# The last attention's first maximum ahead of its values, and a wait before three weight subtractions on GpSimd

### Which function is being tuned?

```python
def _L2_ffn_ref(hidden_states, gate_w, Wg, Wu, Wd, Sg, Su, Sd):
    ...
    logits = x @ gate_w
    top_v, top_i = jax.lax.top_k(logits, K)
    top_p = jax.nn.softmax(top_v, axis=-1)
    combine = jnp.zeros((T, E), x.dtype).at[jnp.arange(T)[:, None], top_i].add(top_p)
    g = jnp.einsum('th,ehi->tei', x, Wg)
    u = jnp.einsum('th,ehi->tei', x, Wu)
    d = jnp.einsum('tei,eih->teh', jax.nn.silu(g) * u, Wd)
    expert_out = jnp.einsum('te,teh->th', combine, d)
    shared = jax.nn.silu(x @ Sg) * (x @ Su) @ Sd
    return (expert_out + shared).reshape(b, s, h)

def _L3_attn_ref(hidden_states, Wq, bq, Wk, bk, Wv, bv):
    ...
    scores = jnp.einsum('bngh,bmgh->bnmg', q, k) / scale
    probs = jax.nn.softmax(scores, axis=-1)
    ctx = jnp.einsum('bnmg,bmgh->bngh', probs, v).reshape(b, n, d)
    return ctx
```

### What does the change do?

In GpSimd's program, ahead of the lower part 5 of the third FFN, a wait for the shares of step 0 (VectorE's second `shares` increment). In VectorE's last attention, `maximum` is called ahead of `values`, in the first step and when the second begins.

```diff
             if l == "f2":
                 for n in range(3, len(SPLIT["a2"])):
+                    if n == 5:
+                        pool.wait_ge(*W(s, "shares", 0, 2, 2))
                     lower_part("a2", n)
...
             first_pairs(TAIL3 // 2, PAIRS3)
+            maximum(0, 0)
             values(0)
-            maximum(0, 0)
             for i in range(STEPS):
...
                 resid(i, 0)
                 if more:
+                    maximum(i + 1, 0)
                     values(i + 1)
-                    maximum(i + 1, 0)
                 else:
```

### What does the profiler show before the change?

The page is one execution under the profiler, slowest core; times in us unless marked ns, Lnnn a source line. Parts: engine busy times, 40 slices in busy tenths (PEclk is TensorE's granted clock), DMA queues, the critical chain, the costliest instruction groups (busy, mean ns, idle before and its releaser), DMA issues.

```text
span 751.6 us, 11214 instructions; the slowest of 8 cores (737.0 to 751.6 us)
## 1 busy us (share of the span) xinstructions
PE 619.8 (82%) x3718; PEld 445.1 (59%) x3718; DVE 438.8 (58%) x903; ACT 379.1 (50%) x704; POOL 282.5 (38%) x255
## 2 busy tenths in 40 slices
PE   4899979999799987776999999958585388998970
PEld 3566547877566533453677667536364277897860
DVE  4877745151678722258666666879889634333432
ACT  3577777362487662453565455657432034443430
POOL 4056641100000003334666367305886804315004
PEclk9899999999599886796999999969997579999995
DMA  2131410000000017000000000191000111111001
GB/s 65 44 104 30 113 29 1 1 0 1 1 3 2 3 42 204 0 1 0 1 1 0 1 1 1 56 314 32 1 5 0 47 39 39 55 39 43 19 24 54
DMA packets 36664, 26.60 MB, mean 35 GB/s; under 512 B 4801, under 2 KB 34802, under 8 KB 36610
## 3 DMA queue, kind: packets, MB, share of 16 engines
q1 hardware_dynamic: 35586, 23.79, 11.3%
q0 software_dynamic: 1024, 2.10, 0.9%
HBM read 20.25 MB, written 5.51 MB: 34 GB/s over the span
## 4 chain that ended last, share of the span: by engine, by line
PE 61%; DVE 14%; POOL 7%; ACT 6%; issue 6%; DMA 2%; another core or an unknown queue 2%; SPq 0%; POOLq 0%; DVEq 0%; ACTq 0%
PE banks L1503 10%; PE banks L1536 6%; PE banks L1991 5%; PE banks L1783 5%; PE banks L1360 5%; PE banks L1413 4%; PE banks L1372 3%; PE banks L1396 2%; PE banks L1967 2%; DVE neg_max L2150 2%; POOL early_r L707 2%; PE banks L2013 2%; ACT early L917 2%; POOL mid L833 2%
## 5 line engine op out<-in xcount | busy, mean ns | idle before, releaser
L2150 DVE TENSOR_REDUCE neg_max<-banks 128x4 f32<-128x1024 f32 x64 | 78.3, 1224 | 29.9 <-PE banks L1372 21.3
L819 POOL TENSOR_TENSOR early<-early 128x512 f32<-128x512 f32 (+1 forms) x48 | 71.4, 1511 | 53.1 <-DVE early L2407 30.8
L1503 PE MATMUL banks<-xTr,early_r 128*128 128x512 f32 (+1 forms) x304 | 80.4, 409 | 4.7 <-DVE early L2407 4.7
L1503 PEld LDWEIGHTS banks<-xTr,early_r 128*128 128x128 f32 (+1 forms) x304 | 54.9, 186 | 24.0 <-DVE early L2407 5.2
L917 ACT ACTIVATE early<-banks 128x1024 f32<-128x1024 f32 x64 | 64.9, 1014 | 5.5 <-PE banks L1396 5.0
L2414 DVE TENSOR_TENSOR early_r<-early,wg_upper 128x512 fp32r<-128x512 f32 (+2 forms) x52 | 44.1, 854 | 35.4 <-ACT wg_upper L1153 35.4
L1360 PE MATMUL banks<-xT,aug 128*128 128x256 f32 x192 | 57.0, 427 | 3.5 <-DVE early L2127 2.3
L1372 PE MATMUL banks<-k_p,q_p 64*128 64x256 f32 (+1 forms) x256 | 35.6, 359 | 13.3 <-DVE neg_max L2150 9.6
L688 POOL TENSOR_TENSOR rstd<-mv,epsc 128x2 f32<-128x2 f32 x8 | 1.7, 214 | 115.2 <-DVE mv L2179 115.2
L1360 PEld LDWEIGHTS banks<-xT,aug 128*128 128x128 f32 x192 | 36.6, 210 | 11.0 <-DVE early L2127 3.2
L1372 PEld LDWEIGHTS banks<-k_p,q_p 64*128 64x128 f32 (+1 forms) x256 | 21.7, 207 | 35.5 <-issue 16.3
(11 more groups left out here) (302 smaller groups left out, 1612.6 us busy)
## 6 DMA issues: line engine op xcount, KB each, us to landing
early<-in_L_ffn_h_wT SPq DMA_DIRECT2D x8, 256.0 KB, 2.9
early<-in_L_ffn_W SPq DMA_DIRECT2D x2, 1024.0 KB, 8.9
early<-in_L_ffn_Wg SPq DMA_DIRECT2D x2, 1024.0 KB, 14.6
early<-in_L_ffn_Wl SPq DMA_DIRECT2D x2, 1024.0 KB, 12.7
sorted<-max SPq DMA_DIRECT2D x2, 960.0 KB, 6.9
aug<-sorted SPq DMA_DIRECT2D x6, 320.0 KB, 3.8
result<-mid SPq DMA_DIRECT2D x30, 64.0 KB, 1.5
mid<-in_L_ffn_Wg SPq DMA_DIRECT2D x1, 1408.0 KB, 9.4
```

Source lines behind the costliest of these rows:

```text
L819: pool.tensor_tensor(h, h, share2[0:n, j % 2, :], op=ALU.mult).then_inc(s["scaled"], 1)
L1503: ins = pe.matmul(to, w[a], x[:, b, :], start=(k == 0), stop=(k == 2))
L2150: dve.tensor_reduce(neg_max[:, g % 2, :, 2 * pair:2 * pair + 2].rearrange("p q b -> p b q"), banks[:, 2:4, :].rearrange("p b (q n) -> p b ...
```

### What were the times without the change?

| | |
|---|---|
| median of 3 runs | 749.43 us |
| lowest and highest | 748.2 and 757.07 us |
| the profiled execution's own time | 753.62 us |
| its span, slowest core (others 737.0 to 747.4) | 751.6 us |
| PE busy | 619.8 us (82%) |
| DVE busy | 438.8 us (58%) |
| ACT busy | 379.1 us (50%) |
| POOL busy | 282.5 us (38%) |
| chain that ended last | PE 61%, DVE 14%, POOL 7%, ACT 6%, issue 6% |

### What was predicted before the run?

The prediction took VectorE's wait for GpSimd, in the third FFN and at the last attention's memsets, as the limit. 4 + 2.4 = 6.4 us off 749.43 gave 743.0 us, range 739 to 748.5.

### What happened to the run time?

New time over old: 0.9922, so faster.

The kernel takes 745.95 us (median of 20 runs, 741.89 to 788.14) where the kernel before takes 750.75 (20 runs); the ratio is 0.9922, interval 0.9901 to 0.9943, so 4.3 to 7.4 us are gained, 5.86 in the middle. The ratio leaves out the long runs of both kernels (up to 788 and 807 us); in the two of the changed kernel the cores of one die ran at a granted clock of 0.78 to 0.86.

What follows compares the result with a forecast made beforehand.

Steps and rivals of the forecast that it cites:

- The main cause in the FFN: Third FFN: VectorE's router multiply of 7.28 us waits for GpSimd's three subtractions; moving them brings the shares about 7.1 us earlier.
- either branch: Third FFN's first down product: some 2 us earlier if VectorE waits for all three moved subtractions, about 6 if it gets between.
- The step that failed: Third FFN: moved subtractions can hold VectorE's hidden subtractions; the down weights themselves are needed later, after the next expert's products.
- The term that was mis-sized: Third FFN: 4 us gained from the moved wait, taken between some 2 and about 6.
- The attention's term: Last attention, first step: maximum ahead of the values held by GpSimd's memsets; subtraction and next scores 2.4 us earlier.
- the second swap: Last attention, second step: values move behind the subtraction, where VectorE has slack before the layer norm; about 0.
- The strongest way to the other side: Third FFN: VectorE's hidden subtractions held for all three GpSimd instructions and the expert multiplies queued behind; gain eaten, 751 us.

### Why was the prediction right?

The kernel got faster for two reasons: a small multiply of the router no longer stands for 7.28 us beside GpSimd's three weight subtractions, and the last attention's first maximum no longer waits for a memset. The sum was forecast as 4 us in the third FFN and 2.4 in the last attention, 743.0 us; 745.95 was measured, a gain of 5.86 us (4.3 to 7.4) against 6.4. (The forecast started from 749.43, the median of three runs; that of 20 is 750.75.) The direction and the range hold. One term was over-sized, and the way to it missed a step. Times called after the start are counted, on each core, from GpSimd's pair of 128x128 weight subtractions that stands just ahead of the three.

- **The main cause in the FFN was named rightly.** GpSimd's three weight subtractions held a 128x32 multiply of the router on VectorE, and the chain behind it. With the wait, that multiply takes 0.38 us instead of 7.28 on every core. With the subtractions cut to an eighth of their elements, in their old place, it takes 0.43: their length was what held it. The Trainium skill says under "SBUF — State Buffer", section "Who interferes with whom", that a VectorE instruction with two inputs in SBUF contends with a GpSimd instruction that reads SBUF, and that whoever issues first has the shared ports for its whole instruction. The trace agrees on which instructions can be held: the multiply and VectorE's subtractions of the hidden values' lower parts read twice from SBUF; a product that reads PSUM ran in 0.68 us beside the same GpSimd work. It differs on who waits and how long. Before the change VectorE waited for all three instructions, not one. In the changed kernel VectorE's first subtraction, 0.44 us behind the start of GpSimd's, took its usual 0.68 us, and GpSimd's 3.34 instead of about 2.3.
- **Held for one, not three.** The forecast left open whether VectorE would be held again for all three subtractions in their new place (2 us gained) or get in between (6), and took 4, the middle. The 2 us do not follow from its rows either: a first hidden subtraction done at 354.8 instead of 355.92 us gains 1.1. VectorE was held once, 2.18 us instead of 0.68. The first down product came 17.5 to 17.9 us after the start on seven cores before and 8.9 on seven after: 8.6 to 9.0 us earlier, more than either branch. The branches left out TensorE's clock: before the change it came out of the stall at a low one (0.61 from 354.7 to 359.3 us on core 1), and its 12 up products there took 4.67 us, and 2.99 after. Nor did the hold delay that product: TensorE was in its up products until 344.86 us on core 1, and the first matmul that reads what was held till 345.46 stands at 346.92.
- **The step that failed: the loss was looked for at the wrong wait.** The forecast said that the moved subtractions cost only through VectorE, since their weights are needed later. They cost 3.75 us through GpSimd's own order: the multiplies by the shares stand behind them, ScalarE waited 4.93 us for the first, and TensorE 2.21 us for ScalarE. Up to TensorE's product that spreads the third expert's share, which comes 21.6 us after the start, 4.6 to 5.0 us were left on seven cores, near the 4 of the forecast; that is luck, since the forecast had too little gained ahead of this point and nothing lost to the queue. With the subtractions cut to an eighth that product comes after 17.85 us; the difference is the 3.75. The idle time is not the whole of it: behind it, on core 1, the 15 matmuls up to that product take 5.64 us (352.50 to 358.14) at a low clock, and 4.06 (350.05 to 354.11) with the subtractions cut. Busy time per window with the granted clock third from the end, the changed kernel first, then the cut one:

```profile
352.50:355.20 2.70, 2.70 (x7) 1.51 (x8) 2.70 (x3) 2.08 (x4) 2.70 (x3) 0.57 0.00 0
```

```profile
350.00:351.40 1.40, 1.40 (x7) 0.99 (x6) 1.40 (x1) 1.24 (x3) 1.40 (x2) 1.00 0.00 0
```

  Putting one of the three behind the multiplies showed both prices at once: ScalarE's wait fell to 2.58 us, but TensorE then waited 1.90 us for the late weights, and that product came later still, 22.1 to 22.8 us after the start.
- **The term that was mis-sized: 4 us, of which 2.5 are left at the FFN's end.** From the start to the first memset of the last attention the eight cores take 147.0 us in the mean instead of 149.5. The rest is given back at a lower granted clock of TensorE. The same view for core 1 before and core 1 after, at the second step's first up products:

```profile
424.00:432.00 8.00, 8.00 (x33) 5.72 (x33) 5.48 (x14) 3.91 (x7) 7.14 (x6) 1.00 0.00 1
```

```profile
414.00:425.00 11.00, 11.00 (x33) 7.59 (x31) 5.41 (x15) 3.40 (x7) 7.30 (x6) 0.69 0.01 2
```

  There 33 matmuls take 8 us at the full 2.4 GHz and 11 where part of the window is at 1.2. Before, three cores run this stretch at the full clock and five lose about 1.6 us there; after, every core loses about 3.2 us: five take 11.7 us between two share products that stand 8.6 us apart at the full clock, and three take 10.2 there and lose another 1.6 us in the first step. Before the change the clock was low where TensorE waited for the router anyway: 0.50 from 350 to 355 us on core 1, where it was busy for 2.44 of 5 us. That the clock takes about 2.2 us in the mean (3.2 after less three times 0 and five times 1.6 before) is read from one trace of each kernel, and it is no fixed price: with the wait alone, so with the same FFN, five cores lost 3.2 us, two 1.6 and one none (it took 143.3 us over the whole stretch), and with the subtractions cut, so without the queue, seven lost 3.2 and one none. Why it falls on a core is open.
- **The attention's term was right.** 2.4 us were forecast from the maximum that no longer waits for the memsets; 2.25 were won at the second scores (7.3 to 5.05 us after the memset), with the swaps alone as with both halves, and at the subtractions of the last FFN's weights 2.5 in the mean with both (2.3 alone).
- **Nothing from the second swap, as forecast.** The values move behind the subtraction there, into VectorE's slack: the layer norm still waits for GpSimd's weight subtractions, 13.75 us after their start before and after, and behind it only 0.1 us is gained up to the second step's layer norm. This swap was not run apart from the first. The chain of after has GpSimd's three instructions and then the layer norm's root, with no VectorE work between:

```profile
524.31 13.48 POOL early_r L707 x3
538.02 1.02 POOL rstd L682
```

- **The strongest way to the other side** was that VectorE would be held for the three subtractions and for the multiplies queued behind them, which would eat the whole gain (751 us). It named the queue, but put its price on VectorE; what was paid, 3.75 us of 8.4 to 8.8, was paid by ScalarE and TensorE waiting for the late multiplies.

In short: the gain is the router's chain set free from GpSimd's subtractions, 8.4 to 8.8 us (some 1.7 of them TensorE's clock behind the stall), less 3.75 for the same subtractions in their new place, less about 2.2 that TensorE's clock takes later, plus 2.5 in the attention. With the wait alone the stretch from the start to the layer norm of the last attention's second step took 3.1 us less, with the swaps alone 2.0, with both 5.1. The times of the parts alone, ratios 0.9992 (0.9954 to 1.003) and 0.9976 (0.9939 to 1.0012), are too wide to show this by themselves.

### What carries over to other kernels?

A tiny VectorE instruction that stands for microseconds beside a long GpSimd instruction may be held by it, as here (7.28 us, and 0.43 with the long ones cut short): read the start and end of both, and try moving the GpSimd work away from chains of small dependent instructions. Then ask what stands behind it in GpSimd's own order, and not only whom it holds; here this queue cost 3.75 us. A few us won in front of a stretch that TensorE fills should be followed to the end of that stretch, core by core, as the granted clock can take part of it back.

### What was not expected of the hardware?

Held VectorE instructions got in at some ends of GpSimd instructions and not at others. Before the change the multiply began at 343.43 us beside the end of GpSimd's pair of 128x128 subtractions and stayed out through the starts of all three long ones behind it (7.28 us); after it, VectorE got in at the end of the first long one (2.18 us). And the hold went the other way too: GpSimd's first long subtraction took 3.34 us instead of about 2.3 while a VectorE subtraction that began 0.44 us later ran at its usual 0.68. What decides it was not tried.

In a stretch that TensorE fills, the granted clock fell on all eight cores of the changed kernel, on seven of eight with the wait alone, and on five of eight before. On core 1 of the changed kernel the window from 411 to 414 us, with TensorE busy for 1.95 of 3 us, went before the fall; at the same place before the change, on core 1 with 0.95 of 2 us busy, none followed, and none on one core of the run with the wait alone. What decides it was not tried.
